# Last expert layer: 32 slots of first choices routed early, the last pair's head moved among the slots, three sum banks

### What does this kernel compute?

```
# block 2, graph layer
h7  = segment_sum(norm * (ln(x) @ W)[col], row) + b      # 100000 edges and self loops
x   = x + relu(h7 @ W1 + b1) @ W2 + b2
# block 2, experts (top 2 of 8)
z    = ln(x)
lg   = z @ Wg + bg + bias                                # 8 logits for each token
w    = softmax(top2(lg))
x    = x + sum over both choices e of w_e * (relu(z @ W1[e] + b1[e]) @ W2[e] + b2[e])
```

### Which lines change?

1. **An early list.** Routing list 1 now covers only the first choices of tiles 0 to 41, and only whole slots: `route_places(1)` rounds each expert's count down instead of up, and the new `keep_listed` marks the tokens that don't fit into the first 32 slots. DVE and PE work on it at items 764 to 792 of the second gathers. The first choices left over are list 2 (24 slots), the second choices are list 3 (56 slots). Lists 2 and 3 are both made beside the slots, from slots 8 and 23 on, with a batch in each of seven successive slots. The number of slots stays 112. PE's routing work now stands at the end of a slot, DVE's behind the gate scaling.
2. **The last pair's head among the slots.** Steps 1 to 12 of pair 24 run in slots 0 to 8, in PSUM bank 4. PE's steps stand ahead of a slot's 16 matmuls. The store of this pair follows the load of `b2e`.
3. **Three sum banks.** `SUM_TILES = 3` leaves bank 7 to the routing during the gathers. `scaled` counts tiles instead of pairs.
4. **Buffers.** The slots' buffers move from `XN` to rows of `X` (tiles 12 to 41) that are stored already, the routing arrays of lists 1 to 3 to tiles 0 to 11, and `b2e` to the gathers' ring, so that its load waits for the last sum.

```diff
-SUM_TILES = 4
+SUM_TILES = 3
+EARLY_TILES = 42
+EARLY = 32
+LIST_AT = (0, 0, EARLY, SLOTS0)
+LIST_SLOTS = (SLOTS0, EARLY, SLOTS0 - EARLY, SLOTS0)
...
         if t >= SUM_TILES:
-            m.wait_ge(scaled, (t - SUM_TILES) // G2 + 1)
+            m.wait_ge(scaled, t - SUM_TILES + 1)
...
+    def keep_listed(l):
+        a = routes[l]
+        vs.then(v.tensor_tensor(by_expert(r_at), by_expert(r_in), a.end.unsqueeze(2).broadcast_to([P, 8, T]), ALU.mult))
+        vs.then(v.tensor_reduce(a.bound, r_at.rearrange("p (e t) -> p t e", e=8), AX.X, ALU.add))
+        vs.then(v.tensor_scalar(a.bound, a.bound, float(LIST_SLOTS[l]), float(P), ALU.min, ALU.mult))
+        vs.then(v.tensor_tensor(a.bound, a.bound, a.pos, ALU.is_gt))
+        if l == 1:
+            vs.then(v.scalar_tensor_tensor(a.chosen[:, 0:T], a.bound, float(E0), a.chosen[:, 0:T], ALU.mult, ALU.add))
+        vs.then(v.scalar_tensor_tensor(a.slot, a.bound, -UNLISTED, a.slot, ALU.mult, ALU.add))
+        v.tensor_scalar(a.slot, a.slot, UNLISTED, None, ALU.add).then_inc(r_ready, 1)
...
+    EARLY_AT = 764
+    def early_list_vector(i):
+        k = i - EARLY_AT
+        if k == 0:
+            early_chosen()
+        if k == 1:
+            route_counts(1)
+        if k == 5:
+            route_places(1)
+        if k >= 8 and k % 2 == 0 and (k - 8) // 2 < RBATCHES:
+            route_hots(1, (k - 8) // 2)
+        if k == 22:
+            route_experts(1, KD * HID1)
+        if k == 24:
+            route_copy(1)
+        if k == 28:
+            route_rows(1)
+    def early_list_tensor(i):
+        k = i - EARLY_AT
+        if k == 3:
+            route_count_sums(1)
+        if k >= 10 and k % 2 == 0 and (k - 10) // 2 < RBATCHES:
+            route_sums(1, (k - 10) // 2)
+        if k == 26:
+            route_turn(1)
...
+    VECTOR_STEPS_AT = {1: 2, 7: 6, 9: 7, 13: 10, 15: 12}
+    SCALAR_STEPS_AT = {3: 3, 5: 4, 8: 6, 11: 8, 14: 11}
+    TENSOR_STEPS_AT = {0: 1, 2: 3, 4: 4, 6: 5, 10: 8, 12: 9}
...
     def ffn1_vector():
-        v.wait_ge(best_done, 2 * HEADS)
-        v.tensor_copy(chosen[:, 0:T], best_at1[:, :, 0])
-        vs.then(v.tensor_copy(chosen[:, T:2 * T], best_at1[:, :, 1]))
-        v.wait_ge(g_tr, HEADS)
-        route_vector(1, KD * HID1)
-        normed_rows_stored(v)
+        pairs_stored(v, SLOT_PAIRS)
...
-            second_choices_vector(i)
             if u >= 0:
                 v.wait_ge(e_y, SLOTS0 + u + 1)
...
+            last_pair_vector(2 * i + 1)
+            later_lists_vector(i)
...
+    LATER_AT = ((2, 8), (3, 23))
+    def later_lists_vector(i):
+        for l, at in LATER_AT:
+            k = i - at
+            if k == 0:
+                if l == 2:
+                    later_chosen()
+                route_counts(l)
+            if k == 2:
+                route_places(l)
+            if 3 <= k < 3 + RBATCHES:
+                route_hots(l, k - 3)
...
     def ffn1_scalar():
-        route_places_scalar(1)
...
+            last_pair_scalar(2 * i - 2)
             u = i - 2
...
             hold_weights(i + 1, regs)
+            last_pair_scalar(2 * i - 1)
...
     def ffn1_tensor():
-        route_tensor(1)
         m.wait_ge(ew_in, EW)
         m.wait_ge(routed, 4)
+        m.wait_ge(g_in, LAST_PAIR)
+        m.wait_ge(g_out, LAST_PAIR)
+        m.wait_ge(scaled, T - 1)
...
             slot_rows_transposed(i + 1)
-            second_choices_tensor(i)
+            last_pair_tensor(2 * i)
...
+            later_lists_tensor(i)
```

More of the change, by code:

```diff
@@ new lines, in route_places @@
+        vs.then(v.tensor_scalar(a.whole, a.whole, 7, None, ALU.arith_shift_right))
+        vs.then(v.tensor_copy(a.tiles, a.whole))
+        vs.then(v.tensor_tensor_scan(a.end, ones[:, 0:8], a.tiles, 0.0, ALU.mult, ALU.add))
+        vs.then(v.tensor_tensor(a.off, a.end, a.tiles, ALU.subtract))
+        vs.then(v.tensor_scalar(a.off, a.off, float(P), -1.0, ALU.mult, ALU.add))
+        vs.then(v.tensor_tensor(a.off, a.off, bank[7][:, 8:16], ALU.add))
+        vs.then(v.tensor_tensor(a.off, a.off, a.run, ALU.subtract))
@@ new lines, in head_tensor @@
+        if n_step == 9:
+            m.wait_ge(g_in, gi + 1)
+            for j in range(n):
+                for k in range(KD):
+                    last = m.matmul(product_bank(gi)[:, j * 8:(j + 1) * 8],
+                                    lhsT=xt2[:, gi % 2, j * D + k * P:j * D + (k + 1) * P],
+                                    rhs=wg1[:, k, :], start=k == 0, stop=k == KD - 1)
+            last.then_inc(g_mm, 1)
+        if n_step == 8:
+            m.wait_ge(applied2, gi + 1)
+            for j in range(n):
+                last = transpose_rows(norm2[:, gi % 3, j, 0:D], turn_bank(gi)[:, j * D:(j + 1) * D])
+            last.then_inc(g_tr, 1)
@@ new lines, in head_tensor @@
+        if n_step == 5:
+            m.wait_ge(c_in, gi + 1)
+            for j in range(n):
+                for k in range(KD):
+                    last = m.matmul(product_bank(gi)[:, j * D:(j + 1) * D], lhsT=ct_b[gi % 2][:, k, j * P:(j + 1) * P],
+                                    rhs=gcn_w[2][:, k, :], start=k == 0, stop=k == KD - 1)
+            last.then_inc(x_mm, 1)
+        if n_step == 4:
+            m.wait_ge(b_in, gi + 1)
+            product(turn_bank(gi), gcn_w[1], bt_b[gi % 2]).then_inc(c_mm, 1)
@@ L2419, in second_sync @@
         parts = list(range(2 * E1))
-        for gi in range(HEADS):
-            a, n = pairs[gi]
+        for gi in range(LAST_PAIR):
             load_pair(gi + 2)
```

613 lines of the change are left out of this document (326 added, 287 removed).

### Where does the old version spend its time?

The page is one execution under the profiler, slowest core; times in us unless marked ns, Lnnn a source line. Parts: engine busy times, 40 slices in busy tenths (PEclk is TensorE's granted clock), DMA queues, the critical chain, the costliest instruction groups (busy, mean ns, idle before and its releaser), DMA issues.

```text
span 3241.9 us, 48743 instructions
## 1 busy us (share of the span) xinstructions
PE 2719.6 (84%) x13681; PEld 2027.9 (63%) x13681; DVE 2092.2 (65%) x5344; ACT 1359.2 (42%) x3444; POOL 2134.5 (66%) x2137
## 2 busy tenths in 40 slices
PE   8777777989899789996898777777777877699999
PEld 6444444677777565555787455555455555599998
DVE  6887898999999887766776344444444444544443
ACT  7445666777777465552111011111111111355554
POOL 2777777777777743413665777777777777166666
PEclk9999989999999989997999888888988878699999
DMA  6333333333333336544565444444444444143443
GB/s 210 104 106 104 103 104 105 109 111 111 111 110 111 110 90 182 171 166 154 179 198 160 120 144 145 143 144 144 144 144 137 131 130 127 48 71 63 69 67 58
DMA packets 207883, 400.27 MB, mean 123 GB/s; under 512 B 47637, under 2 KB 131182, under 8 KB 207360
## 3 DMA queue, kind: packets, MB, share of 16 engines
q0 software_dynamic: 122656, 297.70, 34.7%
q1 hardware_dynamic: 83136, 97.49, 9.2%
q10 hardware_dynamic: 1824, 1.84, 0.2%
HBM read 311.61 MB, written 88.96 MB: 124 GB/s over the span
## 4 chain that ended last, share of the span: by engine, by line
PE 59%; POOL 9%; issue 7%; DVE 6%; DMA 6%; ACT 1%; DVEq 0%; POOLq 0%; ACTq 0%
PE banks4to L992 8%; POOL ring_or_weights L1024 8%; PE banks0to L929 7%; PE banks0to L2579 6%; PE banks4to L2588 6%; PE banks4to L2145 6%; PE banks0to L1826 5%; DMA ring_or_weights<-scaled_and_whole_rows,edge_records_by_src 5%; PE banks4to L1272 5%; PE banks4to L1355 3%; PE banks0to L1582 3%; PE banks0to L2334 2%; PE banks4to L929 2%; PE banks4to L1582 1%; PE banks0to L2359 1%
## 5 line engine op out<-in xcount | busy, mean ns | idle before, releaser
L940 POOL DMA_INDIRECT ring_or_weights<-gather_table,item_other_node x830 | 797.4, 961 | 255.3 <-issue 217.5
L1024 POOL DMA_INDIRECT ring_or_weights<-scaled_and_whole_rows,edge_records_by_src x782 | 743.6, 951 | 240.6 <-issue 213.5
L992 PE MATMUL banks4to<-ring_or_weights,normed 128*128 x1660 | 582.5, 480 | 214.2 <-DMA ring_or_weights<-scaled_and_whole_rows,edge_records_by_src 129.2
L879 DVE TENSOR_SCALAR normed<-iota_row,item_local_node,item_weight 128x128 f32<-128x128 f32 x830 | 296.4, 371 | 506.7 <-PE banks4to L992 491.3
L992 PEld LDWEIGHTS banks4to<-ring_or_weights,normed 128*128 128x128 f32 x1660 | 345.1, 231 | 408.4 <-issue 371.9
L929 PE MATMUL banks0to<-ring_or_weights,normed 128*128 128x257 f32 x1246 | 406.2, 413 | 158.3 <-issue 104.6
L929 PEld LDWEIGHTS banks0to<-ring_or_weights,normed 128*128 128x128 f32 x1246 | 197.8, 193 | 303.1 <-issue 260.2
L891 DVE TENSOR_TENSOR acc_or_weights<-banks0to,acc_or_weights 128x257 f32 x623 | 261.5, 420 | 47.8 <-PE banks0to L929 27.0
L1336 ACT ACTIVATE acc_or_weights<-iota_row,ring_or_weights 128x128 f32<-128x128 f32 x782 | 284.9, 391 | 7.0
L2621 POOL DMA_INDIRECT out_rows<-normed x112 | 177.8, 1587 | 117.3 <-DVE normed L2495 91.4
L1258 ACT ACTIVATE normed<-normed,edge_records_by_src 128x64 f32<-128x64 f32 x784 | 208.0, 340 | 65.5 <-DVE normed L1233 64.0
(11 more groups left out here) (415 smaller groups left out, 4844.3 us busy)
## 6 DMA issues: line engine op xcount, KB each, us to landing
hidden_rows<-normed SPq DMA_DIRECT2D x49, 512.0 KB, 2.7
ring_or_weights<-gather_table,item_other_node POOLq DMA_INDIRECT x830, 2.8
ring_or_weights<-scaled_and_whole_rows,edge_records_by_src POOLq DMA_INDIRECT x782, 2.8
acc_or_weights<-in_L_ffn_Wd SPq DMA_DIRECT2D x8, 1024.0 KB, 6.0
acc_or_weights<-in_L_ffn_W SPq DMA_DIRECT2D x16, 512.0 KB, 6.9
hidden_rows<-x_rows SPq DMA_DIRECT2D x7, 896.0 KB
gather_table<-normed SPq DMA_DIRECT2D x24, 258.0 KB, 3.6
normed<-scaled_and_whole_rows SPq DMA_DIRECT2D x24, 256.0 KB, 4.8
```

Of the source, the lines that this page charges most:

```text
L879: v.tensor_scalar(onehot[:, i % HOT_RING, :], iota[:, :], dloc[:, i:i + 1], wt[:, i:i + 1], ALU.is_equal, ALU.mult).then_inc(hot_made, 1)
L940: g.indirect_dma_start(ring[:, i % RING, 0:D], None, table, IndirectOffsetOnAxis(ap=gidx[:, i:i + 1], axis=0)).then_inc(ring_in[i % RING], 16)
L992: m.matmul(tile_sums[:, ds(to_bank[i % 8], D)], lhsT=onehot[:, i % HOT_RING, :], rhs=ring_flat[:, ds(from_ring[i % 8], D)], start=False, s ...
L1024: g.indirect_dma_start(ring_flat[:, c % RING2 * D:(c % RING2 + 1) * D], None, tab[1], IndirectOffsetOnAxis(ap=gidx_c[:, c:c + 1], axis=0)) ...
```

### What were the times without the change?

| | us |
|---|---|
| median of 3 runs | 3246.5 (3242.53 to 3246.59) |
| the profiled execution's own time | 3243.72 |
| its span in the profile | 3241.9 |
| last second gather issued | 2753.79 |
| first of the slots' 16 matmuls | 2804.94 |
| end of the span | 3241.9 |

### What did the forecast say?

PE alone bounds the slots; before them a seam of short dependent steps, ended by DVE's index list. Starting 37.8 us earlier, less 14.3 paid back in the slots and 1.0 in the gathers, saves 22.5: 3224.0 us, range 3214 to 3236.

### Faster or slower?

The kernel now needs 0.54% less time.

| | before | after |
|---|---|---|
| median | 3246.55 us | 3228.31 us |
| lowest to highest of six | 3242.53 to 3248.48 | 3223.7 to 3230.63 |
| ratio | | 0.9946 (95%: 0.9935 to 0.9956) |
| profiled execution, its span | 3243.72, 3241.9 | 3230.37, 3228.6 |
| last second gather issued | 2753.79 | 2760.84 |

By the medians the change saves 18.2 us. The forecast was a saving of 22.5 (3224.0), within 3214 to 3236. By the spans of the two profiled executions it saves only 13.3 us; why these two differ by less than the medians is the first thing the experiments look at. The first reading is the busy time by stretch of the kernel after: the stretch and its length, then busy time and count of PE, PEld (PE's weight loads), DVE, ACT and POOL, then PEclk, DMA share and GB/s. Beside it belong.

What follows compares the result with a forecast made beforehand.

Steps and rivals of the forecast that it cites:

- The start: First slot matmul of PE comes at 2767.1 instead of 2804.94 us, 37.8 us earlier.
- Rival C: Slots' start: something called ready arrives late, so it moves only by the list's 20.6 us; 3241 us; chance 0.07.
- The stalls of the head (c): Slots 1, 4, 5 and 7: pair 24's head stalls PE 0.9, 1.1, 1.3 and 0.8 us; sum 4.1.
- Rival D: In the slots: stalls smaller than worked out, 14.3 us paid back becomes 8, time 3217 us; chance 0.14.
- The places (d): List 2 beside the slots: DVE's places, lengthened 2.3 us by the keeping, make PE wait 3.5 us.
- The batches of list 2 (b): One list more in the slots: batches delay PE 0.47 us each; with counts and turn 3.7 us.
- The clock (f): Lower PE clock behind list 2's places and at the start, less an old loss: net 1.7 us, 0 to 8.
- the loss given back: Counts in the slots: the old kernel's 1.7 us clock loss behind a 1.51 us stall goes away.
- The gathers: Second gathers: the early list's DVE work costs a lag mostly made up, 1.0 us, from 0 to 8.
- rival A: Second gathers: DVE's work or the shared port delays POOL, 6 to 16 us on top; chance 0.14.
- Rival B: First 16 slots: small stalls keep PE's clock at the lower level, up to 3272 us; chance 0.07.
- The signs: First slot matmul 2767 to 2769; 3.5 us wait in slot 12; none at counts; failure if last gather after 2760.

Runs made afterwards that it cites:

- a_same: The changed kernel as it is, run again beside the kernel before on one chip; 3221.72 us, ratio 0.9932.
- e_best: The changed kernel with the head's steps spread wider, the places in three pieces and list 2's one-hots widened, together; 3207.83 us, ratio 0.989.
- e_wide: The changed kernel with list 2's one-hot matrices 112 instead of 48 columns wide, the added ones empty; 3223.86 us.
- e_split: The changed kernel with the places of lists 2 and 3 dealt out over three successive slots; 3216.88 us, ratio 0.9918.
- e_thin: The changed kernel with the early list's batches every fourth item instead of every second; 3224.06 us.
- b_same: The kernel before, unchanged, run again for its profile on the same chip; 3242.51 us, ratio 1.000.
- e_banks: The kernel before with three sum banks in place of four and nothing else; 3243.51 us, ratio 0.9998.
- e_double: The changed kernel with four more DVE operations in each early-list batch, their results written over; 3226.17 us.
- a_again: The changed kernel once more, as the measure for other runs on its chip; 3224.32 us.

### Why was the prediction right, and where it wasn't?

**What bounded the kernel** was read rightly: the seam ended by DVE's index list, the slots by PE alone. In all thirteen traces the span ends 12.2 us behind the first product of the last slot, whatever the distances add up to, so each microsecond of stall or of PE work among the slots came out as a microsecond of the span.

**The start.** 2767.1 was forecast; a_same has 2767.82, e_best 2767.1, and the first profile has 2774.05 because all its gathers were late. Counted from the last gather the gain is 37.9 us instead of 37.8. Rival C, with 20.6, is out, and the load of b2e held nobody up: DVE's addition of slot 0, which needs it, comes at 2785.5 in the profile after and was released by PE's second product.

**The stalls of the head (c).** Worked out as 0.9, 1.1, 1.3 and 0.8 in slots 1, 4, 5 and 7; the profile shows 0.84, 1.09, 1.36 and 0.81. Who stands behind whom on DVE and ACT was enough to get each to 0.06 us. Rival D, smaller stalls, is out. ACT's timeline of the changed kernel, at the table load in slot 4:

```profile
2795.36 1.28 ACT L683 ACT_TABLE_LOAD   x1
2796.93 0.20 ACT L683 ACTIVATE rstd<-rstd 128x1 f32<-128x1 f32 x1 [0.29 <-DVE rstd L677]
```

The next operation begins 0.29 us behind the load, released by DVE; in slot 7 the load ends at 2811.43 and the exp begins at 2811.45. Slots 4 and 7 cost what the rows with 1.28 us alone had given. The Trainium skill, "ScalarE: Activation LUTs", section "What ACT_TABLE_LOAD costs", has 1.38 us of drain on top; the trace doesn't agree. With it these slots would have lost 2.8 us more, an estimate from that figure.

**The places (d).** 3.5 was forecast, between 1.23 and 5.9; it is 3.82. Half of the places' own time, 2.3 us, was taken for the keeping, and it is 2.3 (2831.43 to 2833.77). DVE's timeline of the changed kernel: the keeping from 2831.43, and behind it the bias of slot 11, for which ACT's relu and, in slot 12, PE's second product waited:

```profile
2831.43 0.57 DVE L1937 TENSOR_TENSOR item_other_node<-item_other_node,x_rows 128x392 f32<-128x392 f32 x1
...
2833.96 0.69 DVE L2606 TENSOR_TENSOR x_rows<-banks0to,normed 128x512 f32<-128x512 f32 x1 [0.19 <-DVE x_rows L1944]
```

**The batches of list 2 (b) were sized too small.** The step took 0.47 us for each, from a row of a list of 112 columns. The new list 2 has 48, and I took the price over as if it depended on the count of matmuls alone. In the slots with a batch it is 4.45 - 3.73 = 0.72 us. With the turn, slots 13 to 20 hold 4.6 us where the sum had 2.8. e_wide changes the width and nothing else and brings 0.25 us back in each of these slots. This is 1.8 of the 3.3 us.

**The clock (f) was sized too small behind the places, and the loss given back was not a steady one.** The sum had 1.7 us for it, like the loss after the stall of 1.51 us. Slot 12 took 10.87 us: 7.1 above an undisturbed one, and the sum had 5.7 (3.5, 0.5 and 1.7). After the wait of 3.82 us the lower level covered the eight products (3.77 instead of 1.89) and the batch (1.05 instead of 0.64), in all 2.6 us instead of 1.7. The other 0.5 are the wait and the narrow batch. Together this is the other 1.4 of the 3.3 us. e_split, where the waits are 0.22, has none of the loss. Its size isn't fixed: behind the same wait e_thin's eight products took 3.44 us and its batch 0.64. Nor did the row from which the 1.7 was taken say what it seemed to: behind the same stall of 1.51 us b_same and e_banks lost under 0.1 us. So the 1.7 given back for it in the sum was one execution's luck.

**The gathers.** 1.0 us was taken, and it is 1.3 over the forty gathers beside the list (51.2 to 51.6 us instead of 50.0 to 50.2, in the eight executions with the early list at this pace). From first to last they are 2.2 us longer on average, 981.9 against 979.7; the other 0.9 lies outside these forty and isn't explained. Its reason wasn't the one given: no lag of DVE that is mostly made up, but single gathers up to 0.6 us longer. The full ring of one-hots was a true reserve, and e_double shows how large: with 11 us more work for DVE the gathers are 3.7 us later. So rival A had a mechanism that exists, but its 6 us need about e_double's work on top: there the forty gathers take 5.9 us longer than in b_same.

**Rival B**, the lower clock through the first slots, didn't come: 0.94 from 2780 to 2800 and 1.00 to 2820, with stalls of 0.8 to 1.4 us in three slots. Only the start and the wait of 3.82 us lowered it.

**The signs.** Those for the counts and the wait in slot 12 came; that for the start came in a_same (2767.8) and not in the first profile. The granted clock over the first 50 us of slots is 0.92, and the longest wait of PE in the seam is 2.2 us. Slots 0 to 12 were to be some 12 us longer than undisturbed ones; they are 18.0 in the first profile and 16.5 in a_same. The prediction's own terms for them come to some 15, so that this sign was added up wrongly. The last gather was behind 2760 in the first profile alone, 2755.4 and 2756.8 in a_same and a_again.

**The sum, mended.** 37.9 - 17.6 - 1.3 = 19.0 us. The three sets of timed runs have 18.2, 21.2 and 18.3. By this the sum with its 22.5 was 3.5 too high, which is list 2's 3.3 us and a little of the gathers. The three sets differ among themselves by 3.0 us, so that the medians alone couldn't tell such an error; the distances do.

### What carries over to other kernels?

A step that goes from an idle seam into a loop bound by PE still costs its own PE time and a stall wherever a bound chain on DVE or ACT stands ahead of the loop's next operation. Both can be added up from rows, and the stalls can be placed away: here the moved work lengthened the slots by 17.6 us, and after cutting the longest DVE block in three, setting the head's steps wider apart and widening the weights by 2.4 (427.14 - 424.76), or 4.5 against b_same's 422.60. First look for the longest uninterrupted block on an engine that the bound engine waits for, as it can be paid twice, in its wait and in the clock behind it: the wait of 3.82 us cost 1.7 to 2.7 us more at the lower clock (e_thin and a_again).

### What was not expected of the hardware?

- Eight matmuls with bf16 weights of 48 columns cost 0.72 us among others, with 112 columns 0.47 us. The weight load of the narrow ones started with its matmul, that of the wide ones 0.21 us ahead.
- A wait of PE of 3.82 us made the eight matmuls behind it take 3.77 instead of 1.89 us and the batch after them 1.05 instead of 0.64; in e_thin, behind the same wait, it was 3.44 and 0.64. A wait of 1.36 us left the matmuls behind it as they were. A wait of 1.51 us was followed by sixteen matmuls in 2.91 us in one execution of the kernel before and in 2.03 us in another.
- POOL's gathers beside a busy DVE kept their median (946 to 947 ns), but 36 of 320 took more than 1050 ns where none of 120 had: 40 of them took 51.5 us instead of 50.1. 33 of the 36 ran beside long tensor_tensors, reductions or scans of DVE.
- The stage of the second gathers began at 1772.2 to 1777.2 us in thirteen executions of kernels that hardly differ up to there. The first profile's gathers had a median of 949 ns, a_same's 946.
